# Transformer block with experts: a residual loaded earlier, block ends without the GpSimd drain, low-rank rows on 128 partitions, and the next expert's weights prepared over three tiles

## The chip, the cores and the metric

The kernel runs on one core of a Trainium2 chip. The metric is the device time of one execution in microseconds (us). TensorE, VectorE, ScalarE and GpSimd (PE, DVE, ACT and POOL in the rows) work beside each other; SyncE (SP) issues most transfers. They meet only through semaphores.

## What is computed

One transformer layer on x of 8 batches x 512 tokens x 256 channels: layer norm with a modulation per batch, attention with 16 heads and a relative bias, a gated residual, a second modulated norm, and 8 experts with low-rank additions, of which each token uses two.

```python
h = _layernorm(x) * (1 + ca) + sa
x = x + ga * attention(h)                   # 16 heads, causal, relative bias
h = _layernorm(x) * (1 + cb) + sb
scores = softmax(h @ Wg.T); expert_weights, expert_indices = top_k(scores, 2)
base = einsum('td,ehd->teh', xf, W)         # _lora_in, for W1 and W3
low = einsum('ter,ehr->teh', einsum('td,erd->ter', xf, A), B)
g = silu(h1) * h3
y = einsum('te,ted->td', gates, y_e)        # y_e: the same form with W2, A2, B2
x = x + gb * y
```

## The kernel before

There are two blocks of code, one after the other. In a block each engine runs its own program, and at the end of a block all engines meet. Both blocks are opened with `nc.Block()`.

**Block 1, `attention`.** Its body is written out for batch 0 ("first"), looped for the batches 1 to 6 ("loop"), written out for batch 7 ("last"), and followed by a rest ("end"). Each body has 16 steps, one per head. Beside the heads run small tasks that share one PSUM bank, `aux`, in a fixed order: in the body of batch b the second half of batch b-1 is done as well, which are its projection (`pr0`, `pr1`), the second norm, and the router (`h2T0`, `h2T1`, `lg`, `pos`). For batch 7 this falls into "end". SyncE loads the residual of batch b-1 in step 2 of the body (`load_residual`): x into the columns `h2` of the buffer `rows`, three modulation rows into `mod_row`, and the gate row four times into the last columns of `rows`. It waits for `rows_free`, which GpSimd raises when the scatter of the batch before has landed. VectorE multiplies a projection half by the gate (L801) after waiting for all six transfers (`xr_in`). In "end" VectorE adds the residual (L937), takes the statistics, and modulates in `rows`. GpSimd writes the token number and the gates beside each row and scatters the rows into the expert's region of `rows_d` in HBM, with eight indirect transfers (L1039).

**Block 2, `experts`.** TensorE first adds up how many rows each expert has. VectorE turns this into a number of tiles of 256 rows, at least `LEAST` = 3. A region is `LEAST` tiles longer than the tokens can fill; behind its rows SyncE writes `LEAST` blocks of pad rows (`pad`), and waits for them before it reads an expert's first tile. An expert runs two written-out tiles and then a loop over the others. A tile on TensorE is: 48 matmuls of 256 columns into four `h_bank`s (L1257), the transposes of the next tile's x (`turn`, L1245), and 24 matmuls for y (L1270). The precision comes from three products of high and low parts. ScalarE does silu, `g_hi`, `x_hi` and, in the middle of the tile, the tile's gates and goals from `tile_m` (`take_meta`). VectorE does the product, `g_lo`, `x_lo` and y plus bias; GpSimd multiplies y by the gates and adds it to the output with two indirect transfers.

**The next expert's weights** are prepared in an expert's two written-out tiles, three of the six weight blocks in each (`fold_range`): TensorE multiplies the low-rank rows (`fold`, L1233 and L1238), which lie in `low_parts` on 48 partitions, VectorE adds the product to `raw` (`merge`), ScalarE rounds it to `w_hi` (`split_high`), GpSimd subtracts to `w_lo` (`split_low`). The blocks of a tile follow its h_banks, one after each. SyncE loads the weights of the expert after next into the `raw` that is free.

**SyncE's order** in an expert e: x of the first tile and `tile_m` of the tile before it; weights 0 to 2; x of the second tile and `tile_m` of the first; weights 3 to 5, each after an h of the first tile; low-rank rows; pads of e+1; then in the loop x of a tile and `tile_m` of the one before. There is one `tile_x` and one `tile_m`: x is loaded when the transposes of the tile before have read it, one tile ahead, and `tile_m` when ScalarE has taken the one before.

## Time and profile before

| | us |
|---|---|
| median of three runs | 1101.38 (1099.29 to 1101.44) |
| profiled execution | 1102.04 |
| its span, first to last instruction | 1100.3 |
| attention, to the last scatter's issue | 0 to 701 |
| end of block 1 to the first expert matmul | 701 to 733 |
| experts' tiles on TensorE | 733 to 1087 |

Times in the rows count from the first instruction of the span. "Idle before" in square brackets is how long the engine had nothing to run, with what ended the idle time. A row that ends in x3 has merged three instructions; its first number is the start of the first, its second the length of all. PEclk is the granted TensorE clock as a share of the full one. TensorE's instructions overlap: what one costs is the distance between starts, not its own length.

### The profile page before, as it was taken

What the parts mean: (1) busy time and instruction counts of PE and PEld (TensorE: products, weight loads), DVE (VectorE), ACT (ScalarE), POOL (GpSimd) and SP (SyncE); (2) the same over time, 40 slices, a digit from 0 to 9 for tenths busy, and PEclk for the clock granted to TensorE, in tenths of its full rate; (3) what the DMA queues carried; (4) which work ended last, traced back from release to release, by engine and by line L of the source; (5) the groups of instructions that cost most, each with busy time, mean ns of one, the idle gap of its engine ahead of it and who ended that gap; (6) DMA issues with size and microseconds to landing.
All of it is one profiled execution on the core that took longest, in us unless ns stands there. A gap on an engine that the chain in (4) does not pass through costs nothing. (4 is left out here: it accounts for less than half of the span.)

```text
span 1100.3 us, 22582 instructions
## 1 busy us (share of the span) xinstructions
PE 925.0 (84%) x6666; PEld 735.7 (67%) x6666; DVE 646.4 (59%) x2108; ACT 601.4 (55%) x1413; POOL 407.1 (37%) x407
## 2 busy tenths in 40 slices
PE   6596897997998997979989854049999999999995
PEld 3263575665665765756757633039999998999995
DVE  4685675775875776767667733035555555555553
ACT  2285575675775775766768720025445445544442
POOL 1043311513333234125121330305556656666554
PEclk9898898998999999999989995558999999999998
DMA  7688746746946766567469030386757747655443
GB/s 222 129 192 187 196 111 111 190 117 127 213 88 169 144 128 176 114 115 196 108 108 230 23 126 24 103 268 169 212 126 166 208 103 201 138 144 142 87 88 48
DMA packets 98049, 158.14 MB, mean 144 GB/s; under 512 B 12916, under 2 KB 58741, under 8 KB 97070
## 3 DMA queue, kind: packets, MB, share of 16 engines
q1 hardware_dynamic: 80862, 124.13, 46.2%
q0 software_dynamic: 17104, 33.10, 13.4%
q14 instruction: 55, 0.45, 0.2%
q8 instruction: 28, 0.46, 0.2%
HBM read 104.23 MB, written 65.76 MB: 154 GB/s over the span
## 5 line engine op out<-in xcount | busy, mean ns | idle before, releaser
L637 ACT ACTIVATE probs<-s_bank,neg_max 128x512 f32<-128x512 f32 (+3 forms) x512 | 254.5, 539 | 110.6 <-DVE neg_max L908 109.4
L908 DVE CUSTOM_DVE_ANT_0 s_bank<-s_bank,bias_w 128x512 f32<-128x512 f32 (+3 forms) x512 | 241.0, 511 | 49.7 <-PE s_bank L472 37.6
L493 PE MATMUL t_bank<-ident,probs 128*128 128x128 f32 x1280 | 213.4, 282 | 15.4 <-DVE probs_t L917 7.8
L472 PE MATMUL s_bank<-k_st,q_st 128*128 128x512 f32 (+3 forms) x512 | 175.4, 386 | 57.0 <-DMA k_st<-qk_d 32.6
L493 PEld LDWEIGHTS t_bank<-ident,probs 128*128 128x128 f32 x1280 | 148.3, 145 | 50.0 <-issue 16.2
L1257 PE MATMUL h_bank<-x_hi,w_hi 128*128 128x256 f32 x560 | 164.1, 293 | 1.5 <-DVE x_lo L1375 1.5
L1321 ACT ACTIVATE silu<-h_bank,b 128x256 f32<-128x256 f32 x140 | 66.5, 475 | 176.2 <-PE h_bank L1257 176.2
L646 ACT COPY probs_t<-t_bank 128x512 f32<-128x512 f32 (+1 forms) x256 | 123.7, 483 | 70.1 <-PE t_bank L493 70.0
L1257 PE MATMUL h_bank<-x_lo,w_hi 128*128 128x256 f32 x560 | 160.3, 286 | 0.0
L1257 PE MATMUL h_bank<-x_hi,w_lo 128*128 128x256 f32 x560 | 160.0, 286 | 0.0
L472 PEld LDWEIGHTS s_bank<-k_st,q_st 128*128 128x128 f32 x512 | 90.3, 197 | 103.1 <-ACT probs L637 51.4
L1382 DVE SCALAR_TENSOR_TENSOR h_bank<-h_bank,b,silu 128x256 f32<-128x256 f32 x140 | 69.0, 493 | 127.5 <-ACT silu L1321 127.5
L1441 POOL DMA_INDIRECT out_x<-y_sb,goal x70 | 110.3, 1575 | 38.0 <-issue 28.9
L917 DVE COPY probs_t<-t_bank 128x512 f32<-128x512 f32 x128 | 88.1, 689 | 56.1 <-PE t_bank L493 42.6
L1257 PEld LDWEIGHTS h_bank<-x_hi,w_hi 128*128 128x128 f32 x560 | 108.0, 193 | 11.1 <-issue 9.2
L1257 PEld LDWEIGHTS h_bank<-x_hi,w_lo 128*128 128x128 f32 x560 | 107.5, 192 | 0.0
L1257 PEld LDWEIGHTS h_bank<-x_lo,w_hi 128*128 128x128 f32 x560 | 107.4, 192 | 0.0
L509 PE MATMUL y_bank<-probs_t,v_sb 128*32 128x512 f32 (+3 forms) x1024 | 92.9, 460 | 0.9 <-ACT y_un L655 0.9
L1270 PE MATMUL yb<-w_hi,g_hi 128*128 128x256 f32 x280 | 83.3, 297 | 1.2 <-DVE g_lo L1386 1.1
L1270 PE MATMUL yb<-w_hi,g_lo 128*128 128x256 f32 x280 | 78.4, 280 | 0.0
L1270 PE MATMUL yb<-w_lo,g_hi 128*128 128x256 f32 x280 | 78.4, 280 | 0.0
L1421 POOL TENSOR_TENSOR w_lo<-raw,w_hi 128x512 fp32r<-128x512 f32 x42 | 60.6, 1725 | 45.0 <-ACT w_hi L1298 45.0
(185 smaller groups left out, 1531.0 us busy)
## 6 DMA issues: line engine op xcount, KB each, us to landing
q_st<-qk_d SPq DMA_DIRECT2D x128, 128.0 KB, 4.7
k_st<-qk_d SPq DMA_DIRECT2D x128, 128.0 KB, 4.6
rows_d<-pad_d SPq DMA_DIRECT2D x24, 521.0 KB, 6.1
raw<-in_w_all SPq DMA_DIRECT2D x48, 256.0 KB, 3.7
tile_m<-rows_d SPq DMA_DIRECT2D x35, 265.0 KB, 3.8
tile_x<-rows_d SPq DMA_DIRECT2D x36, 256.0 KB, 3.5
qk_d<-part_hi SPq DMA_DIRECT2D x32, 256.0 KB, 4.5
qk_d<-part_lo SPq DMA_DIRECT2D x32, 256.0 KB, 4.8
```

What stands on the lines that cost most here:

```text
L472: mm = pe.matmul(s_bank[n % 4][:, col:col + w], q_st[m][:, hl, j * P:(j + 1) * P], k_st[m][:, hl // 2, 0:w], start=True, stop=True)
L493: mm = pe.transpose(t_bank[n % 2][:, col:col + P], probs[h % 4][:, src:src + P], k.ident[:])
L509: mm = pe.matmul(y_bank[32 * hq:32 * hq + 32, st * P:T], v_sb[m][:, st, h % HH, :], probs_t[:, h % 8, PT_AT[st]:PT_AT[st] + w], start=(st ...
L637: nc.scalar.activation(probs[i % 4][:, P_AT[j]:P_AT[j] + w], s_bank[(3 * i + slot) % 4][:, col:col + w], ACT.Exp, bias=neg_max[:, i % 4, j ...
L646: nc.scalar.copy(probs_t[:, h % 8, at:at + w], t_bank[(3 * h + slot) % 2][:, 0:w]).then_inc(pt_act, 1)
L908: v.tensor_tensor_reduce(s, s, k.bias_w[:, i, T - w:T], -1.0, BIG, ALU.add, ALU.min, neg_max[:, i % 4, j:j + 1]).then_inc(biased, 1)
L917: v.tensor_copy(probs_t[:, h % 8, at:at + w], t_bank[(3 * h + slot) % 2][:, 0:w]).then_inc(pt_dve, 1)
L1257: mm = pe.matmul(h_bank[m][:, which * FT:(which + 1) * FT], w[:, 2 * which + kc, m * P:(m + 1) * P], xs[:, kc, :], start=(q == 0), stop=(q ...
L1270: mm = pe.matmul(yb[u][:, 0:C], gs[:, m, u * P:(u + 1) * P], w[:, 4 + m // 2, (m % 2) * C:(m % 2 + 1) * C], start=(m == 0 and q == 0), sto ...
L1321: nc.scalar.activation(silu[:, m, :], h_bank[m][:, 0:FT], ACT.Silu, bias=b13[:, 0, e, m:m + 1]).then_inc(silu_ready, 1)
L1382: v.scalar_tensor_tensor(out=h_bank[m][:, 0:FT], in0=h_bank[m][:, FT:2 * FT], scalar=b13[:, 1, e, m:m + 1], in1=silu[:, m, :], op0=ALU.add ...
L1441: g.indirect_dma_start(out, bass.IndirectOffsetOnAxis(ap=goal[:, u:u + 1].bitcast(U32), axis=0), y_sb[:, u, :], None, compute_op=ALU.add). ...
```

## The change

- `LEAST` is 4: at least four tiles per expert, regions and pads of four blocks, one more pad block per expert on SyncE's queue.
- Three tiles of an expert are written out, with two weight blocks in each (`fold_range`), on all engines.
- Both blocks are opened with `no_gpsimd_drain=True`.
- `load_last_residual`: the residual of batch 7 is loaded at the start of "end" into `xin`, without waiting for the scatter; `mod_row` waits for the second norm of batch 6, and only the gate rows wait for the scatter, under a semaphore of their own that GpSimd waits for. VectorE waits for the two others.
- `low_parts` has 128 partitions. GpSimd clears both buffers at the start of block 2, and SyncE waits for that. The low-rank rows of expert 0 are loaded behind its weights, not ahead of them.

```diff
-LEAST = 3
+LEAST = 4
...
-        block = ctx.enter_context(nc.Block())
+        block = ctx.enter_context(nc.Block(no_gpsimd_drain=True))
...
+            def load_last_residual():
+                p = B - 1
+                sp.wait_ge(aux_free, start_turn("last", p))
+                sp.dma_start(xin[:], x[p].rearrange("(t p) c -> p t c", p=P)).then_inc(last_in, 16)
+                sp.wait_ge(h2_done, p)
+                sp.dma_start(mod_row[:].rearrange("p n c -> p (n c)"),
+                             mod_d[p:p + 1, 0:3 * C].partition_broadcast(P)).then_inc(last_in, 16)
+                sp.wait_ge(rows_free, p + 1)
+                for tt in range(TT):
+                    sp.dma_start(rows[:, tt:tt + 1, ROW - C:ROW], mod_d[p:p + 1, 3 * C:4 * C].partition_broadcast(P)
+                                 ).then_inc(last_gb_in, 16)
...
-                    dve.wait_ge(xr_in, 96 * (bb + 1))
+                    if kind == "end":
+                        dve.wait_ge(last_in, 32)
+                    else:
+                        dve.wait_ge(xr_in, 96 * (bb + 1))
...
-                            v.tensor_tensor(x1[:], x1[:], h2, ALU.add).then_inc(x1_done, 1)
+                            v.tensor_tensor(x1[:], x1[:], xin[:], ALU.add).then_inc(x1_done, 1)
...
-        low_parts = [sb(f"low_parts{i}", [LOWROWS, LOWCOLS], F32R) for i in range(2)]
+        low_parts = [sb(f"low_parts{i}", [P, LOWCOLS], F32R) for i in range(2)]
...
-            return range(3 * part, 3 * part + 3)
+            return range(2 * part, 2 * part + 2)
...
-            load_low(0)
             for j in range(6):
                 load_weights(0, j)
+            sp.wait_ge(low_clear, 1)
+            load_low(0)
...
+                for i in range(1, 3):
+                    load_rows(e * REGION + i * FT, base[e] + i)
+                    load_meta(e * REGION + (i - 1) * FT, base[e] + i)
                     if e + 2 < E:
-
-                        sp.wait_ge(split_done, e + 1)
-                        for j in range(3):
-                            load_weights(e + 2, j)
-                            sp.wait_ge(h_read, 4 * base[e] + 1 + j)
-                            sp.nop(nofuse=True)
-                load_rows(e * REGION + FT, base[e] + 1)
-                load_meta(e * REGION, base[e] + 1)
-                if e + 2 < E:
-                    if e == 0:
-                        sp.wait_ge(split_done, 1)
-                    for j in range(3 if e else 0, 6):
-                        sp.wait_ge(h_ready, 4 * base[e] + 1 + j % 3)
-                        sp.nop(nofuse=True)
-                        load_weights(e + 2, j)
+                        for j in range(3 * i - 3, 3 * i):
+                            sp.wait_ge(h_ready, 4 * base[e] + 4 * i - 3 + j % 3)
+                            sp.nop(nofuse=True)
+                            load_weights(e + 2, j)
...
-                for part in range(2):
+                for part in range(3):
...
+            for i in range(2):
+                g.memset(low_parts[i][:].bitcast(F32), 0.0).then_inc(low_clear, 1)
```

**SyncE at the end of attention.** The first row is the last transfer of batch 6, then come those of batch 7. Before:

```order
L340 DMA out_x<-x 128x4x256 [waits x1_done]
L331 DMA rows<-in_x 128x4x256 [waits rows_free]
L332 DMA mod_row<-mod_d 128x768
L335 DMA rows<-mod_d 128x256 x4
L340 DMA out_x<-x 128x4x256 [waits x1_done]
```

Now:

```order
L355 DMA out_x<-x 128x4x256 [waits x1_done]
L343 DMA xin<-in_x 128x4x256 [waits aux_free]
L346 DMA mod_row<-mod_d 128x768 [waits h2_done]
L350 DMA rows<-mod_d 128x256 [waits rows_free]
L350 DMA rows<-mod_d 128x256 x3
L355 DMA out_x<-x 128x4x256 [waits x1_done]
```

The x rows go to another buffer and wait for other things; the four gate rows stay behind `rows_free`.

**SyncE in an expert's first tiles,** from `tile_m` of the tile in hand (`raw` is a weight block, `pad_d` the source of the pads). Before:

```order
L1169 DMA tile_m<-rows_d 128x2x265 [waits meta_taken]
L1140 DMA raw<-in_w_all 128x512 [waits h_ready] x3
L1144 DMA low_parts<-low_d 16x2304 [waits folded]
L1144 DMA low_parts<-low_d 16x2304 x2
...
L1157 DMA rows_d<-pad_d 16x8336
...
L1157 DMA rows_d<-pad_d 16x8336
...
L1157 DMA rows_d<-pad_d 16x8336
...
L1163 DMA tile_x<-rows_d 128x2x256
...
L1169 DMA tile_m<-rows_d 128x2x265
```

Now:

```order
L1192 DMA tile_m<-rows_d 128x2x265 [waits meta_taken]
...
L1162 DMA raw<-in_w_all 128x512 [waits h_ready]
...
L1162 DMA raw<-in_w_all 128x512 [waits h_ready]
...
L1162 DMA raw<-in_w_all 128x512 [waits h_ready]
L1166 DMA low_parts<-low_d 16x2304 [waits folded]
L1166 DMA low_parts<-low_d 16x2304 x2
...
L1180 DMA rows_d<-pad_d 16x8336
...
L1180 DMA rows_d<-pad_d 16x8336
...
L1180 DMA rows_d<-pad_d 16x8336
...
L1180 DMA rows_d<-pad_d 16x8336
...
L1186 DMA tile_x<-rows_d 128x2x256
...
L1192 DMA tile_m<-rows_d 128x2x265
```

The three weights ahead of the low-rank rows wait for the second tile, and the `tile_x` and `tile_m` at the end stand behind four pads.

**TensorE in an expert's first tile,** the folds among the h matmuls, and the transposes that follow them. Before:

```order
L1233 MATMUL fold_bank<-low_parts 128x512 [waits low_in1,merged]
...
L1233 MATMUL fold_bank<-low_parts 128x512 [waits merged]
...
L1233 MATMUL fold_bank<-low_parts 128x512 [waits merged]
...
L1257 MATMUL h_bank<-x_hi,w_lo 128x256
L1245 MATMUL turn_bank<-ident,tile_x 128x128 [waits rows_in]
```

Now:

```order
L1252 MATMUL fold_bank<-low_parts 128x512 [waits low_in1,merged]
...
L1252 MATMUL fold_bank<-low_parts 128x512 [waits merged]
...
L1276 MATMUL h_bank<-x_hi,w_lo 128x256
L1264 MATMUL turn_bank<-ident,tile_x 128x128 [waits rows_in]
...
L1252 MATMUL fold_bank<-low_parts 128x512 [waits merged]
```

The third fold has left the tile; the last row is the first fold of the second tile.

## Rows read from the trace of the kernel before

**Rows 1.** The page, part 1: busy us (share of the span) xinstructions.
```profile
PE 925.0 (84%) x6666; PEld 735.7 (67%) x6666; DVE 646.4 (59%) x2108; ACT 601.4 (55%) x1413; POOL 407.1 (37%) x407
```

**Rows 2.** Timeline, 653 to 669: start us, us, engine line op names shapes [idle before].
```profile
653.26 0.47 PE L433 MATMUL aux<-bp_parts,ones_r 128*128 128x256 f32 x1
...
654.22 1.85 SPq L335 DMA_DIRECT2D rows<-mod_d  x4
662.65 0.69 DVE L801 TENSOR_TENSOR x<-aux,mod_row 128x512 f32<-128x512 f32 x1 [13.87 <-DMA rows<-mod_d]
...
663.40 2.08 PE L432 MATMUL aux<-wp,y_t 128*128 128x256 f32 x4 [9.67 <-DVE x L801]
...
667.82 1.22 DVE L937 TENSOR_TENSOR x<-x,rows 128x1024 f32<-128x1024 f32 x1
```

**Rows 3.** GpSimd: instructions by line (ns min/median/max, starts), and its timeline at 917.
```profile
L182 POOLq DRAIN  x1: 6524/6524/6524, 703.2 to 703.2; - x1
...
L1078 POOLq DRAIN  x1: 3429/3429/3429, 1096.6 to 1096.6; - x1
...
916.99 1.57 POOL L1441 DMA_INDIRECT out_x<-y_sb,goal  x1 [0.30 <-issue]
918.00 4.37 POOL L1421 TENSOR_TENSOR w_lo<-raw,w_hi 128x512 fp32r<-128x512 f32 x3
```

**Rows 4.** Timeline of the experts' start, TensorE and VectorE.
```profile
730.12 1.12 PE L1245 MATMUL turn_bank<-ident,tile_x 128*128 128x128 f32 x4 [7.88 <-DMA tile_x<-rows_d]
...
731.89 0.69 DVE L1375 TENSOR_TENSOR x_lo<-turn_bank,x_hi 128x512 fp32r<-128x512 f32 x1 [4.50 <-ACT x_hi L1303]
```

**Rows 5.** Stretches of three tiles: busy (xinstructions) PE PEld DVE ACT POOL, PEclk, DMA.
```profile
902.66:911.67 9.01, 9.01 (x78) 9.01 (x77) 4.72 (x11) 4.23 (x12) 4.61 (x4) 1.00 0.72 178
911.67:922.85 11.18, 11.18 (x82) 9.81 (x81) 6.49 (x14) 5.83 (x15) 8.38 (x7) 1.00 0.80 206
922.85:934.38 11.53, 11.35 (x83) 10.06 (x82) 6.49 (x14) 5.89 (x15) 8.50 (x8) 1.00 0.78 221
```

**Rows 6.** The transposes of two experts' stretches: length, PE busy (xcount), PEld busy, clock.
```profile
780.10:820.80 40.70, 2.40 (x16) 1.86 (x16) 1.00 0.70 170
...
861.90:911.60 49.70, 2.99 (x20) 2.32 (x20) 1.00 0.63 154
```

**Rows 7.** Timeline of TensorE: transposes in a plain tile, and a fold.
```profile
908.42 0.60 PE L1245 MATMUL turn_bank<-ident,tile_x 128*128 128x128 f32 x4
...
912.99 0.28 PE L1257 MATMUL h_bank<-x_hi,w_lo 128*128 128x256 f32 x1
913.21 0.50 PE L1233 MATMUL fold_bank<-low_parts 48*128 48x512 f32 x1
...
913.85 0.28 PE L1257 MATMUL h_bank<-x_lo,w_hi 128*128 128x256 f32 x1
```

**Rows 8.** Single transfers issued at 921.02, 922.50, 923.99: KB, us to landing.
```profile
rows_d<-pad_d SPq DMA_DIRECT2D x1, 521.0 KB, 5.1
...
rows_d<-pad_d SPq DMA_DIRECT2D x1, 521.0 KB, 6.1
...
tile_m<-rows_d SPq DMA_DIRECT2D x1, 265.0 KB, 6.1
```

**Rows 9.** Timeline of SyncE's queue in the first tile of expert 4.
```profile
913.37 4.42 SPq L1140 DMA_DIRECT2D raw<-in_w_all  x3
...
921.02 1.98 SPq L1157 DMA_DIRECT2D rows_d<-pad_d  x3
...
923.99 0.46 SPq L1169 DMA_DIRECT2D tile_m<-rows_d  x1
```

**Rows 10.** Timeline of ScalarE in the second tile of expert 4.
```profile
930.16 0.91 ACT L1311 ACTIVATE scale<-tile_m 128x256 f32<-128x256 f32 x2 [0.31 <-DMA tile_m<-rows_d]
```

**Rows 11.** Stretches in attention, columns as in rows 5.
```profile
487.00:492.00 5.00, 0.61 (x7) 0.38 (x5) 3.05 (x11) 2.09 (x5) 0.00 (x0) 1.00 0.68 85
492.00:499.00 7.00, 7.00 (x33) 5.42 (x34) 1.47 (x10) 0.75 (x2) 1.67 (x3) 0.52 0.22 76
```

More of the change, by code:

```diff
@@ L259, in attention @@
             sem(n) for n in ("x_in", "xr_in", "x1_kept", "scattered", "preset_in"))
-        tokens_set, pads_set, low_raw_in, low_cut, low_out, gates_set = (
-            sem(n) for n in ("tokens_set", "pads_set", "low_raw_in", "low_cut", "low_out", "gates_set"))
+        last_in, last_gb_in, tokens_set, pads_set, low_raw_in, low_cut, low_out, gates_set = (
+            sem(n) for n in ("last_in", "last_gb_in", "tokens_set", "pads_set", "low_raw_in", "low_cut", "low_out", "gates_set"))
         hankel_in = [sem(f"hankel_in{i}") for i in range(4)]
@@ L381, in body @@
                 for i in range(STEPS):
-                    if i == 2 and kind != "first":
+                    if kind == "end" and i == 0:
+                        load_last_residual()
+                    elif i == 2 and kind in ("loop", "last"):
                         load_residual(b - 1)
@@ L936, in body @@
                             dve.wait_ge(aux_free, turn_of(kind, b, "pr1") + 1)
-                            v.tensor_tensor(x1[:], x1[:], h2, ALU.add).then_inc(x1_done, 1)
+                            v.tensor_tensor(x1[:], x1[:], xin[:], ALU.add).then_inc(x1_done, 1)
                         ln_stats(1, b, x1, x1_done, b)
                         if kind == "end":
+                            dve.wait_ge(rows_free, B)
                             modulate(B)
@@ L984, in set_pads @@
                 pool.dma_start(pad_d[0:2 * FT, :].rearrange("(u p) c -> p u c", p=P), rows[:]).then_inc(preset_in, 16)
-                pool.dma_start(pad_d[2 * FT:LEAST * FT, :].rearrange("(u p) c -> p u c", p=P), rows[:, 0:2, :]).then_inc(preset_in, 16)
+                pool.dma_start(pad_d[2 * FT:LEAST * FT, :].rearrange("(u p) c -> p u c", p=P), rows[:]).then_inc(preset_in, 16)
                 pool.dma_start(out[B * T:B * T + 2 * FT, :].rearrange("(u p) c -> p u c", p=P), rows[:, :, 0:C]
@@ L1009, in after @@
                     deviations(1, B)
+                    pool.wait_ge(last_gb_in, 16 * TT)
                 else:
@@ L1110, in experts @@
         cnt_bank = fold_bank
-        biases_in, counted, cnt_done = (sem(n) for n in ("biases_in", "counted", "cnt_done"))
+        biases_in, counted, cnt_done, low_clear = (sem(n) for n in ("biases_in", "counted", "cnt_done", "low_clear"))
         padded = [sem(f"padded{i}") for i in range(LEAST)]
@@ L1131, in fold_range @@
         def fold_range(part):
-            return range(3 * part, 3 * part + 3)
-        block = ctx.enter_context(nc.Block())
+            return range(2 * part, 2 * part + 2)
+        block = ctx.enter_context(nc.Block(no_gpsimd_drain=True))
         @block.sync
@@ L1174, in _ @@
             load_rows(0, 0)
+            sp.wait_ge(low_clear, 2)
             load_low(1)
@@ L1186, in _ @@
                     load_meta((n[e - 1] - 1) * FT + (e - 1) * REGION, base[e])
+                elif E > 2:
+                    sp.wait_ge(split_done, 1)
+                for i in range(1, 3):
+                    load_rows(e * REGION + i * FT, base[e] + i)
+                    load_meta(e * REGION + (i - 1) * FT, base[e] + i)
                     if e + 2 < E:
[L1189 to L1190 removed]
+                        for j in range(3 * i - 3, 3 * i):
+                            sp.wait_ge(h_ready, 4 * base[e] + 4 * i - 3 + j % 3)
+                            sp.nop(nofuse=True)
                             load_weights(e + 2, j)
[L1192 to L1195 removed]
                 if e + 2 < E:
[L1197 to L1202 removed]
                     sp.wait_ge(folded, 6 * (e + 1))
@@ L1207, in _ @@
                     pad(e + 1)
-                with sp.Fori(2, n[e]) as i:
+                with sp.Fori(3, n[e]) as i:
                     load_rows(i * FT + e * REGION, base[e] + i)
@@ L1285, in _ @@
                 pe.wait_ge(split_done, e + 1)
-                for part in range(2):
+                for part in range(3):
                     tile(e, base[e] + part, fold_range(part) if e + 1 < E else ())
-                with pe.Fori(2, n[e]) as i:
+                with pe.Fori(3, n[e]) as i:
                     tile(e, base[e] + i, ())
@@ L1340, in _ @@
             for e in range(E):
-                for part in range(2):
+                for part in range(3):
                     tile(e, base[e] + part, fold_range(part) if e + 1 < E else ())
-                with act.Fori(2, n[e]) as i:
+                with act.Fori(3, n[e]) as i:
                     tile(e, base[e] + i, ())
@@ L1406, in _ @@
             for e in range(E):
-                for part in range(2):
+                for part in range(3):
                     tile(e, base[e] + part, fold_range(part) if e + 1 < E else ())
-                with dve.Fori(2, n[e]) as i:
+                with dve.Fori(3, n[e]) as i:
                     tile(e, base[e] + i, ())
@@ L1447, in _ @@
             for e in range(E):
-                for part in range(2):
+                for part in range(3):
                     tile(e, base[e] + part, fold_range(part) if e + 1 < E else (), very_first=(e == 0 and part == 0))
-                with pool.Fori(2, n[e]) as i:
+                with pool.Fori(3, n[e]) as i:
                     tile(e, base[e] + i, ())
```

## The prediction

> **What bounds the kernel now.** Start with the page's shares and span [rows 1]: TensorE is busy 84% of the span, but that is a mean over two stages and a valley between them. So three stretches are read apart. First the end of attention in the timeline [rows 2]: VectorE can scale the last projection only at 662.65, 13.87 us after its last work, because the residual's transfers were issued once the scatter had freed `rows`; TensorE, done with the first projection half at 653.7, idles 9.67 us. Then the two block ends [rows 3]: GpSimd spends 6.52 us and 3.43 us in a DRAIN that all engines wait for. Then the start of the experts [rows 4]: the first matmul waits for x, x for the transposes, and these for `tile_x`, the last thing to land, at 730.1; VectorE had split the weights and then idled 4.50 us before `x_lo` at 731.89, so the weights have that much to spare. From there to the end TensorE is the bound: a tile without preparation takes 9.01 us with TensorE and its weight load busy all of it [rows 5]. A tile with preparation of the next expert takes 11.18 or 11.53.
>
> **The last residual.** The x load for batch 7 goes into `xin` and the gate row into `mod_row` before the end part, so `pr0` no longer waits. On the new path VectorE starts when TensorE's first half ends: 653.26 + 0.47 = 653.7, then 0.69 for the product, the second half on TensorE, 0.69 and 1.22 for the sum. The second half took from 663.40 to 667.1 (VectorE's product of it, 0.69, lies between that and the sum at 667.82), 3.7 us at the lower clock; the first half, with the same ten matmuls, was through in 2.2 at the upper one. With 2.2 the sum ends at 653.7 + 0.7 + 0.1 + 2.2 + 0.1 + 0.7 + 1.3 = 658.8, with 3.7 at 660.3; before it ended at 669.04. That is 10.2 or 8.7 us; I take 10, since the activity before is the same as in the first half. What is late next: `rows<-mod_d` for the last batch still waits for the scatter. Its four issues start at 653.3 instead of 654.22, and before they and the two ahead of them had all landed by 662.65; GpSimd wants them after `rstd`, which moves from 672.6 to 662.6. So they are just in time, and cost nothing up to 0.5 us. The new wait of SyncE on `h2_done` has only the transfers of this end part queued behind it, and is met some 25 us before they are wanted.
>
> **The drains.** Every engine waits for both [rows 3]. Removed, they give back 6.5 and 3.4 us. Bounds: zero, if the same work is only done later by GpSimd or after the program, and the full 9.9. I take the full sum, because inside a block GpSimd shows no such pause behind an indirect transfer: the second scatter of a tile, 916.99 + 1.57, still ran when `w_lo` started at 918.00 [rows 3].
>
> **At least four tiles.** Counting the transposes in each expert's stretch, four to a tile [rows 6], the eight rows read x16 five times and x20 three times: every expert already has four or five tiles, 35 in all, so no tile is added. What stays is a fourth pad block of 521 KB per expert on SyncE's queue, ahead of `tile_x`. Its price comes from landings in one queue [rows 8]: the first pad landed at 921.02 + 5.1 = 926.1, the third (issued at 922.5) at 928.6, so a pad takes 1.3 us of the queue (issue alone is 0.7). At the start of the experts this delays `tile_x` by 1.3 us and all behind it: +1.3. The reordered low-rank load and its wait for the memset of 2 x 2304 columns move the first fold by about a microsecond into the 4.5 us of slack: nothing.
>
> **The folds.** Around a fold of 48 rows [rows 7] two matmuls that normally start 0.12 apart twice (0.24) start at 912.99 and 913.85: 0.86, so a fold costs 0.62 us of TensorE. Three of them are 1.87, and the rest of the 2.17 over 9.01 is a wait for `g_lo` behind ScalarE's third split. Now `low_parts` has 128 rows, zeros below, and the fold has the shape of its neighbours. 256 columns start 0.12 apart, so 512 columns, in one piece or two, cost 0.24. Bounds: 0.24 and 0.62; I take 0.24, since transposes and matmuls of one shape follow each other at 0.12 in this stage (the transposes at 908.42 start 5.76 into a plain tile, when its 48 matmuls at 0.12 are through). With two folds and two splits a tile would take 9.5 us. The Trainium skill, "TensorEngine Tiling (Array Packing)", Key Properties, says that changing the tiling mode, not just the tile, drains TensorE; by that rule the 0.38 that a fold costs over its columns goes. The Trainium skill, "TensorE: Matmul & The Clock Gate", Step-by-step, says that the row count does not matter to the loading time of weights; by that rule alone the padding gives nothing, and a fold stays at 0.62 (the fourth rival).
>
> **What moves on SyncE, and the new wait.** Before, weights 3 to 5, the low-rank rows and the pads are issued in the first tile of an expert, and then `tile_x` and `tile_m` [rows 9]. Now weights 3 to 5 wait for the second tile's h, and all the rest is behind them, with one pad more. `tile_x` of the fourth tile and `tile_m` of the third are at the end of that row. In the trace the last weight is issued at 917.46, 5.8 us into the tile, and `tile_m` lands at 923.99 + 6.1 = 930.1: 12.6 later (11.6 to 13.0 over the six experts, mean 12.5). ScalarE was ready for it at 929.85 and waited 0.31 [rows 10], 7.0 us into the second tile. So the margin is nil today. Now: the last weight goes out 5.8 - 2 x 0.38 = 5.0 into the second tile; plus 12.5, plus 1.3 for the pad, `tile_m` lands at 18.8, which is 9.3 into the third tile (9.5 long each). ScalarE wants it at 7.0 - 0.76 = 6.2. It waits 3.1 us, with silu, x_hi and g_hi of that tile queued behind it, which VectorE and TensorE's second product need. `tile_x` lands 0.7 earlier, 8.6, where TensorE's transposes (5.76 into a plain tile, + 0.48) want it at 6.2, with the whole second product queued behind. From `scale` to the next tile's first matmul the trace has 934.38 - 930.16 = 4.2 with a split of 0.6 between that is gone now; I take 3.8. The third tile then lasts 9.3 + 0.1 + 3.8 = 13.2 us, 3.7 too long. This happens in the experts 0 to 5, which load weights; in expert 6 the pads go out two tiles' worth of waits earlier. If queue and landing were better by 3.1 us nothing would be left of it.
>
> **The sum for the experts.** The stretches of the experts 1 to 6 exceed 9.01 per tile by 27.7 us together (4.7, 5.1, 4.7, 4.8, 4.4, 4.3; two of them in [rows 6]). Now five of them exceed it by 0.5 + 0.5 + 4.2 = 5.2, expert 6 by 1.5: 27.5. So what padding saves is given back: -0.2. Expert 0: start +1.3, third tile +4.2, second tile 11.2 to 9.5 (-1.7), and the first, at the lower clock, -0.8 by estimate (one fold less and two cheaper, -2.2 at twice the prices above, against a longer wait for the weights of expert 1, whose landing moves by the pad while the tile gets to its second fold sooner): +3.0 in all. Total: 1102.04 of the profiled execution - 10 - 6.5 - 3.4 - 0.2 + 3.0 = 1084.9; its time stands 0.7 above the median of the runs, so 1084.2. I say 1084.
>
> **Rivals.** (1) The loads come in time. If the burst lands 3 us sooner than reckoned (the fourth pad is hidden, or the calmer second tile leaves the queue freer), 3.7 x 6 = 22 go: 1062. Against it: ScalarE already waits for `tile_m` with three pads. (2) The wait lets TensorE's clock fall. In attention, after five microseconds in which TensorE was busy 0.61, the granted clock was 0.52 for the next 7 us [rows 11], that is at its lower level of 1.2 GHz. A fall half as long, 3.4 us, in each third tile costs 1.7, times six: 1094. (3) Slower: the same fall lasting 6.8 us, as in [rows 11], costs 3.4 per expert, 20 in all: 1104.5. It decides against the change once a fall exceeds 5.8 us (17.4 / 6 = 2.9 lost each). For it speaks that the hole is followed by a second one in the same tile, waiting for `g_lo`; against it that the first hole is 2.4 us, half of that one. (4) Padding gives nothing: tiles of 10.3, 10.3 and 13.1 instead of 9.5, 9.5 and 13.2, so +1.5 in six experts, +2.3 in one: 1095.5. (5) The drains come back elsewhere, 3.4 or 9.9: 1087 to 1094.
>
> **How the numbers follow.** Forecast, waits of 2.5 to 4.5 us: 0.45, 1078 to 1090. Rival 1, all or half of the wait gone: 0.22, 1062 to 1077. Rival 2: 0.12. Rival 3: 0.05. Rival 4: 0.07. Rival 5: 0.09. From 1062 to 1097 leaves out rival 3 and the outer ends of 1, 2 and 5, under 0.2. Within 0.2% (2.2 us, about what a measurement can tell from no change) lies only the edge of 2 and 4: 0.02. Slower: 0.06. Faster: 0.92.
>
> **What would show it.** VectorE's first projection product within 1 us of the matmul (else step one is wrong). No DRAIN of microseconds at either block end. Folds as 128 rows costing 0.24 in a plain tile's rhythm. The tiles of an expert in the pattern 9.5, 9.5, 13.2, 9.0, with transposes waiting for `tile_x` and `scale` for `tile_m` in the third, for the experts 0 to 5 and not in 6. A granted clock of 1.00 through the experts. The forecast is wrong if the third tile is as short as the others (1062) or the clock falls there.

## The result and the profile after

The changed kernel takes 1093.91 us (median of 14 runs, 1088.18 to 1100.37), the kernel before 1100.29 in as many runs beside it: a ratio of 0.9938, 95% interval 0.9914 to 0.9961. So the change is worth 0.6%, where 1.6% was forecast. The profiled execution took 1095.45 us, against 1102.04 before: 6.6 us less, where the sum said 17.2. Times in us are medians of all executions; the ratios leave out an execution that is over 1.5% longer than the fastest of its kernel, which happened once with the drains kept and once with the pads last.

| us | before | after | difference | forecast |
|---|---|---|---|---|
| first h matmul of the experts | 732.73 | 716.40 | -16.3 | -15.2 |
| from there to the last tile's first h matmul | 345.5 | 358.1 | +12.6 | +1.5 |
| from there to the end of the span | 22.0 | 19.2 | -2.8 | -3.4 |

Part 1 of the page hides all of this, since shares are as before [rows 1]; part 2 shows TensorE's clock in 40 slices:

```profile
PE 921.3 (84%) x6666; PEld 740.8 (68%) x6666; DVE 649.0 (59%) x2108; ACT 602.0 (55%) x1413; POOL 412.4 (38%) x409
...
PEclk9799998998998998999989995579989999999998
```

The end of attention, timeline (the rows that answer to [rows 2]):

```profile
651.60 0.69 DVE L821 TENSOR_TENSOR x<-aux,mod_row 128x512 f32<-128x512 f32 x1 [4.98 <-PE aux L450]
652.35 1.13 PE L449 MATMUL aux<-wp,y_t 128*128 128x256 f32 x4 [0.79 <-DVE x L821]
...
654.61 0.69 DVE L821 TENSOR_TENSOR x<-aux,mod_row 128x512 f32<-128x512 f32 x1 [2.32 <-PE aux L450]
655.34 1.23 DVE L957 TENSOR_TENSOR x<-x,xin 128x1024 f32<-128x1024 f32 x1
```

VectorE's first product now follows the matmul and not a transfer, and TensorE's pause of 9.67 us has become one of 0.79. Attention's last `y_bank` matmul ended at 646.6 before and ends at 644.4 now; from it to VectorE's second product were 20.5 us, and are 10.2. VectorE's modulation in `rows`, not shown in the diff, now waits for the scatter of batch 6 itself (`rows_free`). That cost nothing: the last scatter's issue comes 12.4 us earlier, these 10.2 and 2.2 from attention.

The block end, GpSimd and TensorE (timelines; the releaser L182 is the block's end):

```profile
687.81 0.96 POOL L1061 DMA_INDIRECT rows_d<-rows,slot_b  x1 [0.31 <-issue]
691.04 4.00 POOL L1435 MEMSET low_parts<- 128x2304 f32 x2 [2.27 <-POOLq L182]
```

```profile
691.08 0.57 PE L1236 MATMUL fold_bank<-carry,ones 128*128 128x8 f32 x2 [15.54 <-PEq L182]
```

No DRAIN of microseconds stands at L182 any more [rows 3]: from the last scatter's issue to TensorE's count are 3.3 us, 9.9 before.

Now the experts. Expert 4 in stretches of a tile (plain tile before it, its first, second, third and fourth), columns as in [rows 5]:

```profile
896.07:905.08 9.01, 9.01 (x78) 9.01 (x77) 4.72 (x11) 4.24 (x12) 4.62 (x4) 1.00 0.44 87
905.08:915.29 10.21, 10.02 (x81) 9.53 (x79) 5.90 (x13) 5.28 (x14) 7.37 (x7) 1.00 0.71 173
915.29:925.50 10.21, 10.02 (x80) 9.53 (x79) 5.90 (x13) 5.28 (x14) 6.99 (x5) 1.00 0.72 182
925.50:938.85 13.35, 10.23 (x82) 9.62 (x81) 5.89 (x13) 5.37 (x14) 7.29 (x7) 1.00 0.82 247
938.85:947.87 9.02, 9.02 (x79) 9.02 (x78) 4.72 (x11) 4.24 (x12) 4.44 (x3) 1.00 0.36 52
```

The pattern that was forecast was 9.5, 9.5, 13.2, 9.0. The third tile is as reckoned; the first two are 0.7 too long, and that is where most of the missing gain went. In that third tile TensorE waits for `tile_x` and ScalarE for `tile_m` (timelines), both 7.6 to 7.7 us under way behind the pads (single transfers, issued at 926.55 and 927.25):

```profile
934.22 0.55 PE L1264 MATMUL turn_bank<-ident,tile_x 128*128 128x128 f32 x3 [2.07 <-DMA tile_x<-rows_d]
...
935.07 0.91 ACT L1330 ACTIVATE scale<-tile_m 128x256 f32<-128x256 f32 x2 [3.06 <-DMA tile_m<-rows_d]
```

```profile
tile_x<-rows_d SPq DMA_DIRECT2D x1, 256.0 KB, 7.6
...
tile_m<-rows_d SPq DMA_DIRECT2D x1, 265.0 KB, 7.7
```

Then TensorE in the first tile of expert 6, around its two folds (every matmul between them starts 0.12 after the last):

```profile
991.08 0.29 PE L1276 MATMUL h_bank<-x_hi,w_lo 128*128 128x256 f32 x1
991.21 0.39 PE L1252 MATMUL fold_bank<-low_parts 128*128 128x512 f32 x1
991.44 0.28 PE L1276 MATMUL h_bank<-x_hi,w_hi 128*128 128x256 f32 x1
...
992.76 0.27 PE L1276 MATMUL h_bank<-x_hi,w_lo 128*128 128x256 f32 x1
993.05 0.50 PE L1252 MATMUL fold_bank<-low_parts 128*128 128x512 f32 x1
993.38 0.28 PE L1276 MATMUL h_bank<-x_hi,w_hi 128*128 128x256 f32 x1
```

The first fold moves its neighbours from 0.12 to 0.36 apart: 0.24, as forecast. Around the second they stand 0.62 apart: 0.50. It starts at 993.05, since VectorE's merge of the first ended just ahead of it (timeline of VectorE, 992.32 + 0.68), and the merge waited in VectorE's order behind the product with silu:

```profile
991.91 0.49 DVE L1401 SCALAR_TENSOR_TENSOR h_bank<-h_bank,b,silu 128x256 f32<-128x256 f32 x1 [1.10 <-ACT silu L1340]
992.32 0.68 DVE L1389 TENSOR_TENSOR raw<-raw,fold_bank 128x512 f32<-128x512 f32 x1
```

A second wait stands in the second product of the same tile, 0.46 between two matmuls instead of 0.12, and 0.22 to the next one: 0.44 too much. TensorE waits for `g_lo`, VectorE waited for `g_hi`, and ScalarE came to this `g_hi` only at 997.43, behind the second split of a weight and its work on `tile_m` (timelines):

```profile
998.45 0.39 PE L1289 MATMUL yb<-w_hi,g_hi 128*128 128x256 f32 x1 [0.18 <-DVE g_lo L1405]
```

```profile
995.64 0.63 ACT L1317 CAST w_hi<-raw 128x512 fp32r<-128x512 f32 x1
996.16 0.92 ACT L1330 ACTIVATE scale<-tile_m 128x256 f32<-128x256 f32 x2
996.98 0.18 ACT L1332 COPY goal_f<-tile_m 128x2 f32<-128x2 f32 x1
997.06 0.48 ACT L1340 ACTIVATE silu<-h_bank,b 128x256 f32<-128x256 f32 x1
997.43 0.37 ACT L1349 CAST g_hi<-h_bank 128x256 fp32r<-128x256 f32 x1
```

So a tile is 9.01 + 0.24 + 0.50 + 0.44 = 10.19.

Last the clock. In the long third tiles of the experts 0 to 3, behind TensorE's wait for `tile_x`, the granted clock fell (stretches of expert 1's third and fourth tile, clock in the third column from the end):

```profile
784.15:798.92 14.77, 12.05 (x82) 11.35 (x81) 5.90 (x13) 5.38 (x14) 7.28 (x7) 0.83 0.74 235
798.92:808.71 9.79, 9.79 (x78) 9.79 (x77) 4.72 (x11) 4.24 (x12) 4.61 (x4) 0.91 0.35 51
```

The third tiles of the experts 0 to 5 take 13.75, 14.77, 14.74, 13.81, 13.35 and 12.51 us, mean 13.8; the clock stood at 1.00 in the last two alone. Two fourth tiles take 10.21 and 9.79 instead of 9.01.

### The profile page after: what moved, and what is told of

It is laid out like the page before. It is cut to its first block and busy times, and to the rows that moved or that the text cites. A ratio compares the mean times of both kernels' runs of the same rounds, so it can differ in the third digit from the quotient of the medians.

```text
span 1093.7 us, 22496 instructions
## 1 busy us (share of the span) xinstructions
PE 921.3 (84%) x6666; PEld 740.8 (68%) x6666; DVE 649.0 (59%) x2108; ACT 602.0 (55%) x1413; POOL 412.4 (38%) x409
## 5 line engine op out<-in xcount | busy, mean ns | idle before, releaser
L510 PEld LDWEIGHTS t_bank<-ident,probs 128*128 128x128 f32 x1280 | 149.2, 145 | 47.0 <-issue 16.3
L1276 PE MATMUL h_bank<-x_hi,w_hi 128*128 128x256 f32 x560 | 159.8, 285 | 1.5 <-DVE x_lo L1394 1.5
L1289 PE MATMUL yb<-w_hi,g_hi 128*128 128x256 f32 x280 | 85.7, 306 | 7.6 <-DVE g_lo L1405 7.6
L1442 POOL TENSOR_TENSOR w_lo<-raw,w_hi 128x512 fp32r<-128x512 f32 x42 | 64.8, 1845 | 29.6 <-ACT w_hi L1317 29.6
```

What stands on the lines that cost most here:

```text
L510: mm = pe.transpose(t_bank[n % 2][:, col:col + P], probs[h % 4][:, src:src + P], k.ident[:])
L1276: mm = pe.matmul(h_bank[m][:, which * FT:(which + 1) * FT], w[:, 2 * which + kc, m * P:(m + 1) * P], xs[:, kc, :], start=(q == 0), stop=(q ...
L1289: mm = pe.matmul(yb[u][:, 0:C], gs[:, m, u * P:(u + 1) * P], w[:, 4 + m // 2, (m % 2) * C:(m % 2 + 1) * C], start=(m == 0 and q == 0), sto ...
```

## The experiments

Each ratio is against the kernel before in runs beside it, so ratios compare across the lines, and times less so; 0.9938 is the whole change.

| kernel | us | ratio | interval |
|---|---|---|---|
| the two parts at the ends alone | 1082.55 | 0.9857 | 0.9812 to 0.9903 |
| change, residual as before | 1100.01 | 1.0013 | 0.9981 to 1.0046 |
| change, drains kept | 1101.01 | 1.0032 | 0.9997 to 1.0067 |
| change, folds of 48 rows | 1096.31 | 0.9981 | 0.9945 to 1.0017 |
| change, folds further apart | 1082.26 | 0.9879 | 0.9829 to 0.9929 |
| change, `tile_m` taken later | 1086.55 | 0.9903 | 0.9873 to 0.9933 |
| change, three pads | 1078.56 | 0.9821 | 0.9777 to 0.9866 |
| change, not spread | 1088.81 | 0.9900 | 0.9865 to 0.9934 |
| change, pads first | 1072.74 | 0.9806 | 0.974 to 0.9872 |
| pads first, folds apart | 1064.79 | 0.9728 | 0.9668 to 0.9789 |
| pads two by two, folds apart | 1078.17 | 0.9807 | 0.9743 to 0.9871 |
| pads last, folds apart | 1067.8 | 0.9677 | 0.9633 to 0.972 |

**Two parts alone.** The theory at this point: the ends gave what was forecast, the experts gave it back. The kernel before gets `load_last_residual` and `Block(no_gpsimd_drain=True)` twice, and nothing else of the diff.

> The kernel before with two parts of the change alone: the last residual loaded ahead, and no drain at the block ends; experts, pads and folds as before (three pads, 48 rows, two written-out tiles). Theory A (these two are worth what the traces show, and the rest of the change costs time): attention's end 10 us shorter, 6.5 and 3 of the drains, less 2 to 3 for a later tile_x at the experts' start, which the changed kernel showed: 17 us less than before, ratio 0.984 to 0.986, faster than the whole change. Rival B (the gain of the two is given back behind them, in longer landings or in the first expert): a ratio of 0.990 to 0.995, and the spreading with padding costs nothing.

Measured: ratio 0.9857, theory A's number, and faster than the whole change (0.9938; the two intervals do not meet). The rest of the change costs some 0.8%, 9 us. Its first h matmul is at 718.22, and the tiles of its expert 4 are these:

```profile
895.89:907.07 11.18, 11.18 (x82) 9.80 (x81) 6.48 (x14) 5.84 (x15) 8.33 (x7) 1.00 0.89 207
907.07:918.25 11.18, 11.13 (x83) 9.99 (x82) 6.49 (x14) 5.85 (x15) 8.47 (x9) 1.00 0.76 219
918.25:927.30 9.05, 9.05 (x78) 9.05 (x77) 4.72 (x11) 4.24 (x12) 4.50 (x4) 1.00 0.38 63
```

**The residual as before.**

```diff
-                    if kind == "end" and i == 0:
-                        load_last_residual()
-                    elif i == 2 and kind in ("loop", "last"):
+                    if i == 2 and kind != "first":
                         load_residual(b - 1)
...
```

The waits of VectorE and GpSimd that belong to it go back with it.

> The changed kernel with the last residual loaded as before. Theory A: VectorE's second projection product of the last batch starts 20 us after attention's last y_bank matmul again and not 10: 10 us more than the changed kernel, a ratio of about 1.003 to the kernel before. Rival B (something else at the end of attention or the start of the experts takes it up): under 4 us, ratio 0.994 to 0.997.

Measured: 1.0013, 0.75% above the change, 8 us with some 4 of uncertainty either way. In its trace VectorE waits again:

```profile
660.72 0.69 DVE L816 TENSOR_TENSOR x<-aux,mod_row 128x512 f32<-128x512 f32 x1 [13.79 <-DMA rows<-mod_d]
665.71 0.69 DVE L816 TENSOR_TENSOR x<-aux,mod_row 128x512 f32<-128x512 f32 x1 [4.30 <-PE aux L448]
```

The second product starts 21.0 us after the last `y_bank` matmul. Theory A.

**The drains kept.**

```diff
-        block = ctx.enter_context(nc.Block(no_gpsimd_drain=True))
+        block = ctx.enter_context(nc.Block())
```

> The changed kernel with the drain restored at both block ends. Theory A: the two drains cost what they took in the trace of before, 6.5 and 3.4 us: 1104, with the first h matmul 6.5 us later after the end of attention and the end 3.4 later after the last h. Rival B (the work behind them has to be waited for in any case): under 2 us, 1094 to 1096; the changed kernel's end lies 19.2 us after its last tile's first h, against 22.1 before, so 2.8 of the 3.4 show already.

Measured: 1.0032, 0.94% above the change: 10 us, with 4 to 5 either way. The instructions of the two ends, GpSimd's queue:

```profile
L182 POOLq DRAIN  x1: 6528/6528/6528, 686.2 to 686.2; - x1
```

```profile
L1100 POOLq DRAIN  x1: 3330/3330/3330, 1089.3 to 1089.3; - x1
```

The end lies 22.2 us behind the last tile's first h matmul, 3.0 more than in the change; over all traces without drains it lies at 18.2 to 19.2, so this drain is worth 3 to 4 us. At the first drain the traces are less clear. From last scatter to count it costs 6.4, but from count to the first h matmul the change took 25.3, this kernel 23.1. The single transfer of the first `tile_x` shows it, without the drain and with it:

```profile
tile_x<-rows_d SPq DMA_DIRECT2D x1, 256.0 KB, 7.6
```

```profile
tile_x<-rows_d SPq DMA_DIRECT2D x1, 256.0 KB, 5.4
```

In the other kernels without drain and with four pads at the start that stretch was 23.5 to 24.9, and with three pads there (the kernel before against the two parts alone) it went from 22.7 to 23.1. So 0.4 to 2.2 of the 6.5 seem to have come back in the transfers behind; that is read from one trace each, and the runs can't tell 8 from 10.

**Folds of 48 rows.**

```diff
-        low_parts = [sb(f"low_parts{i}", [P, LOWCOLS], F32R) for i in range(2)]
+        low_parts = [sb(f"low_parts{i}", [LOWROWS, LOWCOLS], F32R) for i in range(2)]
```

> The changed kernel with low_parts on 48 rows again (the memset too), all else kept. Theory A (a fold of 48 rows costs 0.62 us, one of 128 rows 0.24, and the second fold's wait for the merge hides behind the first's price): the first two tiles of an expert with folds go from 10.19 to about 10.55, the last h matmul from 6.37 to 6.88 into the tile; 14 x 0.36 = 5 us more than the changed kernel's 1094, third tiles of the experts 0 to 5 unchanged. Rival B (the number of rows is nothing): 10.19 stays, 1094.

Measured: 0.9981, 0.43% over the change, 5 us; the intervals overlap, so the tiles have to decide. A tile with two folds takes 10.67 to 10.71, its transposes start 6.98 into it instead of 6.49. TensorE around the second fold of an expert's second tile:

```profile
918.31 0.27 PE L1276 MATMUL h_bank<-x_hi,w_lo 128*128 128x256 f32 x1
918.51 0.50 PE L1252 MATMUL fold_bank<-low_parts 48*128 48x512 f32 x1
918.94 0.39 PE L1276 MATMUL h_bank<-x_hi,w_hi 128*128 128x256 f32 x1
```

It is 0.63 from h matmul to h matmul, 0.51 more than without a fold, and the next one is 0.10 late as well; both folds together cost 6.98 - 5.76 = 1.22, 0.61 each. So 48 rows have the price forecast, and padding saves 0.49 a tile. Here the clock fell once, not four times, which hides part of the difference.

**Folds further apart.** Were the 0.50 and the wait on `g_lo` due to the spacing?

```diff
-                    if m < len(folds):
-                        fold(e + 1, folds[m])
+                    if m in (0, 2) and len(folds):
+                        fold(e + 1, folds[m // 2])
```

and the same for the merges and splits.

> The changed kernel, with the two folds of a tile behind the first and the third group of 12 matmuls instead of the first and the second, and their merge and high-part split moved along. A tile with folds lasts 10.19 against 9.01 now: 0.24 for the first fold, 0.50 for the second, which waits for the merge of the first, and some 0.4 for a wait on g_lo in the second product. Theory A (the waits come from the folds' spacing): the second fold costs 0.24 as well and g_hi is no longer queued behind the second split: tiles of 9.5 to 9.6, 14 times 0.6 to 0.7 = 8 to 10 us less, 1084 to 1086. Rival B (the 0.50 is the price of a fold that has a wait, wherever it stands): tiles stay at 10.0 to 10.2 and the time at 1094. Third tiles of experts 0 to 5 stay at 13 to 14 in both.

Measured: 0.9879, 0.6% below the change. Both first tiles are 9.75, with TensorE busy throughout:

```profile
889.21:898.96 9.75, 9.75 (x81) 9.47 (x79) 5.89 (x13) 5.37 (x14) 7.19 (x6) 1.00 0.72 174
898.96:908.71 9.75, 9.75 (x81) 9.47 (x79) 5.89 (x13) 5.38 (x14) 7.20 (x6) 1.00 0.77 174
908.71:922.93 14.22, 11.56 (x83) 11.06 (x82) 5.90 (x13) 5.37 (x14) 7.30 (x7) 0.85 0.84 251
```

The last h matmul starts 6.09 into the tile: two folds cost 0.45 together, 0.23 each. So the padded fold does have the forecast price. Theory A holds for the wait for the merge, and for a third of the wait on `g_lo`: the 0.29 that the tile still takes above the folds lies in the second product, where VectorE's last `g_lo` starts at 897.67, after 0.73 of waiting for `g_hi`. The third row is the third tile, here with a fall of the clock, the only one in the experts of this trace.

**`tile_m` taken later.** Is it ScalarE's work on `tile_m` that delays `g_hi`?

```diff
-                        if m == 2:
+                        if m == (3 if len(splits) else 2):
                             take_meta(e, g)
```

> The changed kernel, with ScalarE's work on tile_m (two scales and goal_f) one group later in the tiles with folds: behind g_hi of the third group instead of the second. Theory A (ScalarE's queue causes the wait on g_lo): that wait of some 0.4 us goes from the 14 two-fold tiles (10.19 to 9.8), and the third tiles of the experts 0 to 5, whose silu and g_hi are now queued behind a late tile_m, lose about 1 us: 5 + 6 = 11 us less than 1094. Rival B (x_hi is now queued behind scale, and x_lo is wanted by the next tile's first matmul): the wait only moves to the start of the next tile, time within 2 us of 1094.

Measured: 0.9903; its interval overlaps that of the change. Theory A is half right. The wait that it named is gone from the first two tiles, but they got longer, 10.41, since TensorE now waits for the last `g_lo` (timeline of TensorE):

```profile
905.05 0.38 PE L1289 MATMUL yb<-w_hi,g_hi 128*128 128x256 f32 x1 [0.39 <-DVE g_lo L1405]
```

No wait came at the start of the next tile, as rival B had it. The third tiles take 11.4 to 14.0, mean 12.6. In the change the mean is 13.8, but 13.1 and 13.2 in the two kernels with the same experts (drains kept, residual as before). So they got shorter by 0.5 to 1.2 us, where theory A had 1, since less is queued behind the late `tile_m`.

**Three pads.** The fourth pad block of the experts 1 to 7 is left out.

> The changed kernel, with the fourth pad block of the experts 1 to 7 left out (for these row counts it is not needed). Theory A (each pad costs 1.2 to 1.3 us of the queue ahead of tile_x and tile_m): the third tiles of the experts 0 to 5 are 1.2 us shorter, 7 us in all, 1087, and fewer clock falls. Rival B (the pad is hidden, the landing is set by the number of transfers in flight): within 2 us of 1094.

Measured: 0.9821, 1.2% below the change, 13 us, where 7 were expected. Waits of ScalarE from 735 to 995 (us in all, times, longest), of the change and then of this kernel:

```profile
ACT scale L1330 <- DMA tile_m<-rows_d: 19.3, 6, 4.5
```

```profile
ACT scale L1330 <- DMA tile_m<-rows_d: 7.4, 6, 2.4
```

One pad of 521 KB is worth 2.0 us of this wait by these two traces. With the drains kept and with the residual as before, whose experts are those of the change, the same six waits come to 16.8 and 16.2, which makes 1.6 and 1.5. It is more than 1.3 each time. The clock does not fall once in the experts. Third tiles take 10.85 to 12.68, mean 11.5.

This places the 9 us that the rest of the change costs: with three pads the ratio is 0.9821, against 0.9857 for the two parts alone. The intervals overlap, so whether spreading and padding gain anything is open, but the loss is in the fourth pad.

**Not spread.** Three folds in each of two written-out tiles and SyncE's order of before, with four pads and padded folds.

> The changed kernel without the spreading: three folds in each of two written-out tiles, and SyncE's order of before, with four pads. Theory A (the spreading moved the tail of SyncE's burst out of its cover): first tiles of some 10.7 (three folds, two waits for a merge), second ones of 12 to 13, since the fourth pad puts tile_m 1.2 to 2.3 us past the time at which it is wanted; third and fourth 9.01; no clock falls: 5.5 us over plain tiles per expert against 7.2 now, so 10 to 12 us less than the changed kernel, 1083. Rival B (the fourth pad alone makes the long tile, wherever the burst stands): a second tile of 13.8 and 1090 to 1094.

Measured: 0.9900. The first tiles are 10.63 to 10.70: three padded folds cost 6.93 - 5.64 = 1.29, that is 0.24 + 0.50 + 0.55, the same waits for a merge. The second ones of the experts 0 to 5 are 12.6 to 14.9. In four of them ScalarE waits for `tile_m`, 10.3 us together, as theory A has it; in the two others it waits for `y_sb`, 6.4 us, which neither theory named. One of these is expert 4's, where GpSimd waits for the scatter of the tile before (timelines):

```profile
915.78 0.18 POOL L1458 CAST goal<-goal_f 128x2 int32<-128x2 f32 x1 [6.15 <-DMA out_x<-y_sb,goal]
```

```profile
917.27 0.91 ACT L1334 ACTIVATE scale<-tile_m 128x256 f32<-128x256 f32 x2 [3.10 <-POOL y_sb L1461]
```

So the fourth pad makes a long tile with or without spreading, and spreading made it 0.4% worse by the ratios (0.9938 against 0.9900), which is not shown, since the intervals overlap.

**Pads first.**

```diff
                     load_meta(e * REGION + (i - 1) * FT, base[e] + i)
+                    if i == 1 and e + 1 < E:
+                        pad(e + 1)
                     if e + 2 < E:
...
-                if e + 1 < E:
-                    pad(e + 1)
                 with sp.Fori(3, n[e]) as i:
```

> The changed kernel with one thing moved on SyncE's queue: the four pads of the next expert are issued in the first tile, ahead of the first three weights, and no longer behind the low-rank rows. Theory A (the tail of the burst makes the third tile long): tile_m and tile_x of the third tile have only the low-rank rows ahead of them and land some 7 us earlier, before they are wanted; the third tiles of the experts 0 to 5 fall from 12.5 to 14.8 us (mean 13.8) to the 10.2 of the first two, and the two clock falls that follow them go: 6 x 3.6 + 2 = 24 us less than the changed kernel, some 1070. Rival B (the third tile is long for work of its own, its two folds in halves): the third tile stays near 13, and the time near 1094. Rival C (the pads then hold up the weights or the rows of the second tile): the wait only moves to the first or second tile.

Measured: 0.9806, 21 us less than the kernel before and 1.3% less than the change. Theory A: the third tile is as long as the others, at full clock. Second and third tile of expert 4:

```profile
896.01:907.04 11.03, 10.00 (x81) 9.50 (x79) 5.89 (x13) 5.38 (x14) 4.91 (x6) 1.00 0.89 206
907.04:917.23 10.19, 10.02 (x82) 9.61 (x81) 5.89 (x13) 5.27 (x14) 7.89 (x8) 1.00 0.55 102
```

Four of its tiles have a remainder, 10.64 to 11.12, of which the first of these two is one. Behind it is what rival C had not named, GpSimd waiting for the scatter, which was issued at 892.55 and landed 9.0 us later:

```profile
901.74 0.18 POOL L1454 CAST goal<-goal_f 128x2 int32<-128x2 f32 x1 [5.07 <-DMA out_x<-y_sb,goal]
```

**Pads first and folds apart.**

> Pads first and the folds behind the first and third group together. Theory A (two separate costs, which add): all 20 tiles with folds at 9.75, 20 x 0.44 = 9 us less than the 1072.7 of pads first alone: 1064. Rival B (with shorter tiles the weights, or the scatter that has to be through before scale, come late): some first or second tiles of 10.5 to 11, and 1068 or more.

Measured: 0.9728, 1064.79 us, theory A's number: two costs, which add, though the interval overlaps that of pads first. But three first tiles of 10.2 to 11.5, two second ones of 10.6 and 10.9 and a third one of 10.2 show rival B's remainder too.

**Pads two by two.** Two pads each ahead of the weights of the first and the second tile.

> Folds behind the first and third group, and the four pads of the next expert two by two, ahead of the weights of the first and of the second tile. Theory A (a block of four pads holds up the scatter of the tile before, which y_sb and scale wait for, and makes first or second tiles of 10.2 to 11.5 us instead of 9.75 with all pads in the first tile): these 6 us go, 1058 to 1060. Rival B (two pads ahead of the second tile's loads are too late for the third again): third tiles over 10.5, 1065 or more.

Measured: 0.9807, by 0.8% slower than with all four at once, with intervals that overlap. Neither theory: the third tiles are 9.8 to 11.1, but second ones of 12.4, 12.8 and 13.3 appear. The scatters that had pads beside them landed after 5.5 us in the median, as with all four at once.

**Pads last.** Two experts ahead, behind the loads of the fourth tile (those of expert 1 go out in the first tile of expert 0):

```diff
                 with sp.Fori(3, n[e]) as i:
                     load_rows(i * FT + e * REGION, base[e] + i)
                     load_meta((i - 1) * FT + e * REGION, base[e] + i)
+                if e + 2 < E:
+                    pad(e + 2)
...
```

> Folds behind the first and third group, and the four pads two experts ahead, behind the loads of the fourth tile (the pads of expert 1 in the first tile of expert 0), so that nothing of the third tile, and no weights either, are queued behind them. Theory A (what makes the long tiles is only what stands ahead in SyncE's queue or shares its transfers with the scatter's): all tiles with folds at 9.75, none over 10.2, third tiles too, 1058 to 1060. Rival B (2 MB of pads slow the scatter of a tile wherever they are put, and y_sb, scale and the second product wait for its landing): tiles of 10.2 to 11.5 turn up among the third and fourth, and the time stays at 1064 or more.

Measured: 0.9677, with 1067.8 as the median; 1062.65 is the fastest run of all. The ratio leaves out one execution of six, 1081.72 us, which is the profiled one; with it the means give 0.971. The experts 4 and 5 have the tiles that theory A wanted, the third of expert 4 with four pads moving beside it:

```profile
920.22:929.98 9.76, 9.74 (x83) 9.54 (x81) 5.90 (x13) 5.37 (x14) 5.97 (x6) 1.00 1.04 324
```

The same trace has two tiles of 16.5 and 17.0 us with rival B's wait, each with a fall of the clock, so its length comes from the kernel's own waits; how often they come was not measured. In the first, the pads were issued from 777.30 and landed by 787.8, and the scatter issued at 774.63 and 776.52 had landed only by 788.2, for which GpSimd waited (timeline of GpSimd):

```profile
788.18 0.18 POOL L1456 CAST goal<-goal_f 128x2 int32<-128x2 f32 x1 [7.53 <-DMA out_x<-y_sb,goal]
```

By their intervals this kernel and the one with pads first and folds apart can't be told from each other. Both beat the change and the kernel before.

## Why the prediction was wrong

The forecast was faster by 17, measured 6.4 by the medians. The sign was right, and the 1093.9 lies in the range given, but the size is off by more than half.

- **The last residual: right.** 10 forecast; 10.3 in the trace, 8 in the run without it.
- **The drains: right within what can be told.** 9.9 forecast; 6.6 and 2.8 in the traces, of which 0.4 to 2.2 seem to come back in later landings; 10 with 4 to 5 either way in the run. Rival 5 came in this small part.
- **No tile is added: right**, 35 before and after. **A pad costs 1.3 of the queue: the size was off.** In the burst of expert 4 the pads land 1.1 to 1.3 apart, but the fourth one is worth 1.5 to 2.0 of the wait for `tile_m`.
- **A padded fold costs 0.24, one of 48 rows 0.62: right**, 0.23 and 0.61. The Trainium skill, "TensorEngine Tiling (Array Packing)", Key Properties, says that a change of tiling mode drains TensorE; the pair of 48 and 128 rows agrees with it, by 0.38 a fold, though the traces show only the cost and not what makes it. Rival 4, that padding gives nothing, falls.
- **The step that failed: "With two folds and two splits a tile would take 9.5 us."** It takes 10.19. The second fold waits 0.26 for the merge of the first, which 48 rows had hidden: with 0.62 for a fold, the next came 12 x 0.12 + 0.62 = 2.0 us later, and the merge was ready after 1.8. And the wait for `g_lo` was laid to the third split alone, while two splits and `tile_m` on ScalarE are enough for 0.44. Fourteen such tiles with 0.69 too much are 9.7 us, of the 10.6 that the forecast missed. The folds further apart show it: without the wait for the merge, and with a shorter one for `g_lo`, the tile takes 9.75. The last 0.25 to the forecast was not removed by any run.
- **The new wait: right in place, and in size by luck.** `tile_m` was to land 9.3 into the third tile, `tile_x` 8.6; in expert 4 it was 9.5 and 8.7, and the tile 13.35 where 13.2 was forecast. But the last weight went out 5.3 into the second tile and not 5.0, and `tile_m` landed 14.4 behind it and not 13.8; the second tile's 0.7 too much took both back. Rival 1, loads in time, did not come, and the kernel with pads first shows what it would have been worth: 1.3%.
- **Rival 2, the clock, came in part.** It fell behind four of the six waits. From the first transposes to its end a third tile took 4.6 us in the experts 4 and 5, at full clock, and 5.7, 6.3, 5.2 and 4.9 in the experts 0 to 3: 1.1, 1.7, 0.6 and 0.3 us. The two fourth tiles cost 1.2 and 0.8 more. That is 5.7 us by estimate, where 10 was the rival's price. I had set it beside the forecast at 0.12 instead of adding part of it.
- **Expert 0 was misjudged the other way.** Its first tile fell from 18.19 to 13.21, not by 0.8, since the granted clock rose 5.7 us into it and not 15.5. That is -4.2. The -0.8 was weak in itself: one fold less and two cheaper come to -2.8 at twice the prices, not to -2.2.
- **A small slip in the sum.** The six excesses it lists add up to 28.0, not 27.7; the trace gives 27.8.

In sum: -17.2 + 9.7 (folds) + 5.7 (clock) - 4.2 (expert 0) - 1.1 (start, of which attention itself 2.2 earlier and `tile_x` later by more than forecast) + 0.6 (the end) = -6.5, and 6.6 was measured.

## What to carry to other kernels

When an operation gets cheaper, work out again when its neighbours are ready: a wait that its own length had covered appears in its place. A burst of transfers is costed by what stands behind it in the queue and by every transfer in flight beside it, the scatter of another queue too. And parts of a change that do not depend on each other are worth timing apart: two of them here gave more than all.

## What was not expected of the hardware

- Plain transfers of 521 KB issued by SyncE, which no engine waits for at the time, go with a late landing of GpSimd's indirect scatter. In the trace of pads first, 37 scatters with neither pads nor weights beside them landed after 4.1 us in the median, 22 with pads beside them after 5.4, the slowest after 9.0; without spreading the slowest took 11.6. GpSimd then waited 5.1 to 7.5 us for it. At the last tile of the change, with no pad moving, it waited 2.45 us.
- The granted clock fell to its lower level, 1.2 GHz, for 3.4 or 6.8 us behind four of six similar pauses of TensorE. The pauses of the third tiles were 1.4 and 1.8, 1.8 and 0.9, 2.9, and 2.3 us where it fell, and 2.1 and 1.0, and 1.3 and 1.0 where it did not. With shorter pauses (pads first, three pads) it did not fall once in the experts. That a single kernel's runs lie so wide, 1088 to 1100 for the change, may come from this; that was not tested.
- When the clock rises at the start of the experts differs: between 3 and 16 us into the first tile, which is then 11.9 to 18.3 us long, over all traces of this case. It first rose after 3.2 to 5.7 us in the eleven kernels with padded folds, and after 12.4 to 16.3 in the three with folds of 48 rows. If the padding does this, it is worth more than the 0.38 a fold; with one trace of each kernel that is not shown.
